# Local attention rebuilt around TensorE masking and row-tiled scores, with the dispatch's head reordered

**Profiler page.** One profiled execution on the slowest core, in us unless ns is written; L12 is line 12 of the kernel. 1 busy time (PEld: TensorE's weight loads), 2 busy tenths in 40 slices (PEclk: granted clock), 3 DMA queues, 4 the chain that ended last, 5 costly groups with the idle time before them and its releaser, 6 DMA issues. The chain is left out here.

```text
span 1388.5 us, 21094 instructions
## 1 busy us (share of the span) xinstructions
PE 1043.6 (75%) x5585; PEld 807.7 (58%) x5585; DVE 971.1 (70%) x2954; ACT 642.1 (46%) x1121; POOL 908.1 (65%) x618
## 2 busy tenths in 40 slices
PE   7222308995566657999999986996899999987787
PEld 4000008995455546777777764665777777775554
DVE  6777506776444448998999982666999999984465
ACT  3222103442222226667767662435766676673332
POOL 1777763444777748998988870216989889982210
PEclk9555557998555559999999996998999999998899
DMA  9931117774221200000000000000000000000001
GB/s 273 270 102 50 51 47 181 250 247 131 53 51 53 51 23 1 1 0 0 0 0 0 0 1 0 1 0 1 1 1 0 0 0 0 0 1 0 8 23 31
DMA packets 82607, 66.08 MB, mean 48 GB/s; under 512 B 21394, under 2 KB 69756, under 8 KB 82556
## 3 DMA queue, kind: packets, MB, share of 16 engines
q1 hardware_dynamic: 74220, 48.49, 12.3%
q0 software_dynamic: 8192, 16.76, 4.3%
q10 hardware_dynamic: 144, 0.25, 0.1%
HBM read 33.84 MB, written 31.65 MB: 47 GB/s over the span
## 5 line engine op out<-in xcount | busy, mean ns | idle before, releaser
L959 POOL TENSOR_TENSOR at_rn<-at_ss,at_minus_half 128x16 f32<-128x16 f32 x64 | 242.3, 3786 | 57.3 <-DVE at_ss L1205 54.9
L289 POOL DMA_INDIRECT xbuf<-ds_x1tok,ds_dest x128 | 130.1, 1017 | 74.8 <-issue 39.9
L774 POOL DMA_INDIRECT rc_rows<-obuf,r_ix x128 | 123.5, 964 | 48.1 <-issue 38.7
L968 POOL TENSOR_TENSOR at_qn<-at_t 128x1024 f32<-128x1024 f32 x62 | 148.5, 2395 | 0.0
L1027 PE MATMUL at_p_s<-at_kT,at_qT 128*128 128x256 f32 x512 | 136.8, 390 | 8.4 <-ACT at_kT L1137 4.9
L972 POOL TENSOR_TENSOR at_qn<-at_qn,at_rn 128x1024 f32<-128x1024 f32 x62 | 135.9, 2192 | 8.9
L1044 PEld LDWEIGHTS at_p_o<-at_vaug,at_prT 128*128 128x128 f32 x1024 | 130.0, 193 | 14.0 <-ACT at_prT L1148 9.2
L1143 ACT ACTIVATE at_pr<-at_sm 128x512 f32<-128x512 f32 x128 | 80.7, 630 | 124.1 <-DVE at_sm L1241 123.1
L1044 PE MATMUL at_p_o<-at_vaug,at_prT 128*128 128x65 f32 x1024 | 130.7, 271 | 7.4 <-ACT at_prT L1148 4.1
L1234 DVE CUSTOM_DVE_ANT_0 at_sm<-at_p_s,r_mask 128x128 f32<-128x128 f32 x512 | 117.6, 285 | 22.2 <-issue 22.0
L881 ACT ACTIVATE rc_hr<-rc_p_w,r_bias 128x32 f32<-128x32 f32 x128 | 36.8, 288 | 139.7 <-PE rc_p_w L864 139.7
(11 more groups left out here) (222 smaller groups left out, 2699.4 us busy)
## 6 DMA issues: line engine op xcount, KB each, us to landing
xbuf<-ds_zero SPq DMA_DIRECT2D x5, 2048.0 KB, 17.3
ex_xe<-xbuf SPq DMA_DIRECT2D x32, 320.0 KB, 3.1
obuf<-ex_oe SPq DMA_DIRECT2D x32, 320.0 KB, 2.3
ex_we<-in_L_ffn_w SPq DMA_DIRECT2D x96, 64.0 KB, 2.6
ds_xtok<-in_x SPq DMA_DIRECT2D x4, 512.0 KB, 5.9
xbuf<-ds_x1tok,ds_dest POOLq DMA_INDIRECT x128
r_xc<-in_x SPq DMA_DIRECT2D x4, 512.0 KB
rc_rows<-obuf,r_ix POOLq DMA_INDIRECT x128, 2.5
```

What stands on the lines that cost most here:

```text
L289: pool.indirect_dma_start(xbuf, bass.IndirectOffsetOnAxis(ap=dest[:, b, k:k + 1], axis=0), x1tok[:, b, :], None, bounds_check=SLOTS - 1, o ...
L774: pool.indirect_dma_start(rows[:, u, k, :], None, obuf, bass.IndirectOffsetOnAxis(ap=r.ix[:, c, k:k + 1], axis=0)).then_inc(s_g[u], 16)
L959: pool.tensor_tensor(rn[:, u, :], ss[:, u, :], minus_half[:, :], ALU.pow).then_inc(s_rn, 1)
L968: pool.tensor_tensor(qn[:, u, :], t1[:, u, :], t2[:, u, :], ALU.add).then_inc(s_add, 1)
```

**Old kernel.**

- median of 3 runs: 1388.0 us (1383.68 to 1389.27)
- the profiled execution's own time: 1390.23 us
- its span: 1388.5 us
- mean granted TensorE clock: 0.851
- busy: TensorE products / weight loads: 1043.6 us (75%) / 807.7 us (58%)
- busy: VectorE / ScalarE / GpSimd: 971.1 (70%) / 642.1 (46%) / 908.1 us (65%)

**Task.**

```python
h = shift_token(x)                               # second half of the features moved by one token
q, k, v = jnp.split(h @ wqkv, 3, axis=-1)        # 8 heads of 64
q, k = l2norm(q) * qs, l2norm(k) * ksc           # t / clip(norm(t), 1e-12)
q, k = rotary_xpos(q, k)
sim = jnp.einsum('bhwid,bhwjd->bhwij', bq * 8.0, bk)
sim = jnp.where((i < j) | (i > j + 64) | (j == -1), -finfo.max, sim)
out = jnp.einsum('bhwij,bhwjd->bhwid', softmax(sim), bv)
x = x + out @ wo
```

**Patch.** The mask goes into PSUM first, as a product of an identity and the mask in bfloat16, and the scores are accumulated on top, two heads at a time in the upper and lower 64 rows of TensorE's array, into two PSUM banks. VectorE takes a plain maximum and subtracts it straight from PSUM. The reciprocal norms are made on VectorE, for two tiles at once, from an integer start value in nine short steps spread between other work. GpSimd takes over the cosine product, ScalarE the rounding of the input. Each tile is projected and added by itself. In the dispatch the gates are spread by transposes of a broadcast column, and only the first group is gated ahead of the routing loop; the rest, and the shared expert, are interleaved.

```diff
@@ dispatch: TensorE
             def gates(j):
-                pe.wait_ge(s_diag, j + 1)
...
-                pe.matmul(p_b[:, j % 2, :], ones, diag[:, 4 * j:4 * j + 4, :].rearrange("p b d -> p (b d)"),
-                          start=True, stop=True).then_inc(s_b, 1)
+                for i in range(4):
+                    t = pe.transpose(p_s[:, 128 * i:128 * i + 128],
+                                     g1T[:, 4 * j + i:4 * j + i + 1].to_broadcast([D, N]), ident)
+                t.then_inc(s_b, 1)
...
+            gates(0)
+            tokens_T(0)
+            logits(0)
+            gates(1)
             pe.wait_ge(s_sw, 48)
             for g in range(NG):
+                if g + 1 < NG:
+                    tokens_T(g + 1)
+                    logits(g + 1)
+                if g + 2 < NG:
+                    gates(g + 2)
+                if g >= 1:
+                    shared_out(g - 1)
...
@@ dispatch: VectorE
-            spread(0)
-            spread(1)
-            for j in range(J):
-                if j + 2 < J:
-                    spread(j + 2)
...
+            gated(0)
...
                 dve.tensor_tensor(sc[:, :, :], logits, wide(r1[:, :, 0], E), ALU.subtract).then_inc(s_sub, 1)
+                if g + 1 < NG:
+                    gated(g + 1)
+                if g >= 1:
+                    shared_expert(g - 1)
...
@@ attention: GpSimd
-                pool.tensor_tensor(rn[:, u, :], ss[:, u, :], minus_half[:, :], ALU.pow).then_inc(s_rn, 1)
...
+            def rotate_cos(b, u):
...
+                pool.tensor_tensor(qn[:, u % AU, :].rearrange(view, w=2, h=HEADS), raw[:, u % 2, :].rearrange(view, w=2, h=HEADS),
+                                   tcos[:, :, None, :].to_broadcast([N, 2, HEADS, DH]), ALU.mult).then_inc(s_t1, 1)
...
@@ attention: TensorE
-            def scores(b, r):
...
-                for c in range(2):
-                    m = pe.matmul(p_s[r][:, 256 * c:256 * c + 256], qT[:, 2 * r + c, :],
-                                  kT[:, 2 * r + c, :, :].rearrange("p j n -> p (j n)"), start=True, stop=True)
-                m.then_inc(s_S[r], 1)
+            def scores(b):
+                for p in range(2):
+                    wait(pe, s_sub[p], b)
+                    pe.matmul(p_s[p][:, :], r.ident_h[:, :], r.mask_h[:, None, :].to_broadcast([N, 4, N]),
+                              start=True, stop=True, skip_group_check=True)
                 wait(pe, s_Tqc, b + 1)
+                wait(pe, s_Tkc, b + 1)
+                for c in range(4):
+                    for p in range(2):
+                        rows = slice(DH * p, DH * p + DH)
+                        m = pe.matmul(p_s[p][:, 128 * c:128 * c + 128], qT[rows, c, :], kT[rows, c, :],
+                                      start=False, stop=True, skip_group_check=True)
+                m.then_inc(s_S, 1)
...
-                    m = pe.matmul(p_v[:, :], wo[:, c, :], oT[:, c, :, :].rearrange("p b n -> p (b n)"),
-                                  start=(c == 0), stop=(c == 3))
+                    m = pe.matmul(p_v[:, 0:N], wo[:, c, :], oT[:, c, :], start=(c == 0), stop=(c == 3))
                 m.then_inc(s_wo, 1)
...
+            for b in range(4):
                 project_qk(b, b)
                 project_v(b, b, 0)
...
+                    scores(b)
                     if exists(b - 1):
+                        transpose_o(b - 1, b + 4 if exists(b + 3) else B)
+                    if exists(b + 4):
+                        project_qk(b + 4, u)
                     if exists(b - 1):
+                        out_project(b - 1)
                     transpose_p(b, LO)
+                    if exists(b + 4):
+                        project_v(b + 4, u, b)
+                    output(b, u, LO)
+                    transpose_p(b, HI)
                     if exists(b + 1):
+                        transpose_q(b + 1, u + 1)
+                        transpose_k(b + 1, u + 1)
+                    output(b, u, HI)
...
@@ attention: VectorE
-                for j in range(4):
-                    m = dve.tensor_tensor_reduce(out=sm[r][:, j, :], in0=p_s[r][:, 128 * j:128 * j + 128], in1=mask[:, :],
-                                                 scale=1.0, scalar=3 * MASKED, op0=ALU.add, op1=ALU.max,
-                                                 accum_out=mx[:, r, j:j + 1])
...
+            def rsqrt(y, step, last_ss, last_qn):
...
+                if step == 1:
+                    ins = dve.tensor_scalar(ya[:, :].bitcast(I32), ny[:, :].bitcast(I32), -0.5, RSQRT_START, ALU.mult, ALU.add)
...
+            def largest(b, p):
+                wait(dve, s_S, b + 1)
+                dve.tensor_reduce(mx[:, p, :], p_s[p][:, :].rearrange("p (c n) -> p c n", c=4), X, ALU.max).then_inc(s_mx[p], 1)
...
+            def below_max(b, p):
+                wait(dve, s_mx[p], b + 1)
+                wait(dve, s_P[p], b)
+                dve.tensor_tensor(sm[p][:, :, :], p_s[p][:, :].rearrange("p (c n) -> p c n", c=4),
+                                  mx[:, p, :, None].to_broadcast([N, 4, N]), ALU.subtract).then_inc(s_sub[p], 1)
...
```

More of the change, by code:

```diff
@@ L156, in parts @@
         self.center = sb("center", [D, D])
+        self.ident_h, self.mask_h = (ctx.enter_context(nc.sbuf_tensor(f"r_{n}", [N, N], BF16)) for n in ("ident_h", "mask_h"))
     def load(self, q, a, sem):
@@ L305, in _, with copy_x1T, copy_z @@
             act.activation(warm[:, 2:3], warm[:, 0:1], ACT.Exp)
-            def exp(g):
+            def copy_x1T(j):
+                act.wait_ge(s_t, j + 1)
+                act.activation(x1T[:, 4 * j:4 * j + 4, :], p_t[:, 1, :].rearrange("p (b n) -> p b n", b=4),
+                               ACT.Copy).then_inc(s_x1T, 1)
+            def copy_z(j):
+                act.wait_ge(s_zo, j + 1)
+                act.activation(zT[:, :, 4 * j:4 * j + 4].rearrange("p n b -> p b n"),
+                               p_t[:, 0, :].rearrange("p (b n) -> p b n", b=4), ACT.Copy).then_inc(s_zc, 1)
+            copy_x1T(0)
+            for g in range(NG):
                 act.wait_ge(s_sub, g + 1)
                 act.activation(sc[:, :, :], sc[:, :, :], ACT.Exp).then_inc(s_exp, 1)
-            for j in range(J):
[L311 to L316, removed]
+                if g + 1 < NG:
+                    copy_x1T(g + 1)
                 if g >= 1:
-                    exp(g)
+                    copy_z(g - 1)
                 act.wait_ge(s_zh, g + 1)
@@ L356, in logits, with shared_out @@
                 pe.wait_ge(s_x1T, j + 1)
+                if j >= 2:
+                    pe.wait_ge(s_sub, j - 1)
                 for i in range(4):
-                    to = p_l[:, 4 * j + i, :] if j > 0 else p_s[:, E * i:E * i + E]
-                    m = pe.matmul(to, x1T[:, 4 * j + i, :], wgT[:, :], start=True, stop=True)
+                    m = pe.matmul(p_l[:, j % 2, E * i:E * i + E], x1T[:, 4 * j + i, :], wgT[:, :], start=True, stop=True)
                 m.then_inc(s_l, 1)
-            for j in range(5):
-                gates(j)
+            def shared_out(j):
+                pe.wait_ge(s_zm, j + 1)
+                if j >= 1:
+                    pe.wait_ge(s_zc, j)
+                pe.matmul(p_t[:, 0, :], sw[:, 2, :], zh[:, :], start=True, stop=True).then_inc(s_zo, 1)
+            gates(0)
             tokens_T(0)
-            gates(5)
-            tokens_T(1)
             logits(0)
[L368 to L373, removed]
+            gates(1)
             pe.wait_ge(s_sw, 48)
             for g in range(NG):
+                if g + 1 < NG:
[5 more added lines that the diff above has]
+                    shared_out(g - 1)
                 pe.wait_ge(s_M, g + 1)
@@ L387, in _ @@
                 pe.matmul(p_b[:, 1, :], sw[:, 1, :], tokens, start=True, stop=True).then_inc(s_zh, 1)
[L388 to L391, removed]
+            shared_out(NG - 1)
         @block.vector
@@ L413, in _, with gated @@
             dve.wait_ge(s_gs, 1)
[L414 to L418, removed]
-            spread(0)
-            spread(1)
-            for j in range(J):
-                if j + 2 < J:
-                    spread(j + 2)
+            dve.tensor_scalar(g1T[:, :], gateT[:, :], 1.0, None, ALU.add).then_inc(s_g1, 1)
+            def gated(j):
                 bs = slice(4 * j, 4 * j + 4)
@@ L793, in _ @@
             dve.tensor_copy(r.center[:, :], r.cm[:, 0:128])
+            dve.tensor_copy(r.ident_h[:, :], ident)
+            dve.tensor_copy(r.mask_h[:, :], r.mask[:, :])
             dve.memset(xl[D // 2:D, :, 0:1], 0.0)
@@ L884, in _ @@
             turns(act, T, turn)
+AU = 4
+LO, HI = 0, 1
+RSQRT_START = 519526879.0
+RSQRT_SCALE = 3.375 * 3.375
 def exists(b):
     return not isinstance(b, int) or 0 <= b < B
[L891 to L898, removed]
 def attention_phase(nc, r, layer, xl):
@@ L915, in attention_phase @@
         sq = kit.sb("sq", [N, 2 * INNER])
[L916 to L918 removed]
+        minus_half = kit.sb("minus_half", [N, 32])
```

(246 more changed lines are left out.)

231 lines of the change are left out of this document (73 added, 158 removed).

**After the run.** Change in run time: +8.2%.

The changed kernel takes 1501.9 us (1499.4 to 1503.3, 4 runs) against 1386.3 us for the kernel before (the median of 4 runs): a ratio of 1.082, 95% interval 1.080 to 1.085. The profiled execution has a span of 1497.6 us at a mean granted clock of 0.832.

A forecast was written before the change was run, and what follows sets the result against it. Three engines bind attention almost equally before the change, TensorE after it. From 1388 us, 45 us come off over 64 attention tiles and 8 us in the dispatch: 1335 us, range 1297 to 1372.

The forecast's parts named there:

- GpSimd from 9.1 to about 7.7 us a tile: Attention tiles: GpSimd loses the 3.78 us power and gains the 2.38 us cosine product, 9.1 to about 7.7 us.
- VectorE at 7.5 us a tile with nine short steps: Attention tiles: VectorE loses masked maximum, cosine product and cast, gains plain maxima and nine short steps per two tiles: 7.5 us.
- The strongest way to slower: Attention scores: half-height passes don't overlap, TensorE's tile grows to 10.6 us, giving 1418 us; chance of slower overall 0.08.
- A tile at 9.3 us: Steady attention: with overlapping halves TensorE falls slightly under 9.1 busy us, few gaps; 10.0 becomes 9.3 us, saving 45 us.
- Dispatch 8 us earlier: Head of the dispatch: seven gatings and the diagonals leave it, so GpSimd's scatters start 8 us earlier.

**Why the prediction was wrong.**

The prediction was 1335 us, faster; the time was 1501.9 us, 8% slower. **The main cause is one small VectorE instruction.** The reciprocal norms are made in nine short steps on VectorE. Step 3 of them, a 128x32 product that takes 0.18 to 0.19 us alone, stood between the reciprocal and the division of the attention output, and there took 2.30 us, because GpSimd's 2.35 us add had started 0.09 us before it. TensorE needs the division, and waited 2.0 us in 28 of the 64 tiles. With the division put ahead of that step, and nothing else changed, the kernel took 1409.1 us: 93 us of the 116 us lost. With a like product placed in the same way in the other tiles it took 1591.9 us, 90 us more.

Of the 93 us, 28 waits of 2.0 us make 57. Most of the other 36 us go with TensorE's clock: behind such a wait the granted clock fell to 0.52 for some 7 us (704 to 711 us), and the score products took up to 2.08 us instead of 1.16. Behind 18 of the 28 waits they took 1.6 us or more. Two tiles took 22.69 us where the clock stayed up (609.72 to 632.41 us) and up to 24.91 us where it fell (632.41 to 657.32). The twelve pairs of tiles from 562.82 to 848.26 us, eight of them slow, took 13.2 us more than twelve pairs of 22.69; at that rate 18 slow pairs cost about 30 us, an estimate. With the division first the clock stood at 1.00 in steady attention.

Point by point:

- **GpSimd from 9.1 to about 7.7 us a tile: right.** Its four instructions a tile sum to 2.35 + 2.38 + 1.90 + 0.63 = 7.3 us.
- **VectorE at 7.5 us a tile with nine short steps: this step failed.** It added up durations, as if an instruction took the same beside any other, and asked only for VectorE's sum, not for who stands behind a step in its queue. VectorE was busy 8.7 us a tile (208.7 us in the 24 tiles from 562.82 to 848.26 us). The trace of before warned of it: the limit from below of the sums of squares, a 128x16 operation, took 0.17 us at best but 0.63 at the median, and the rounding of the input 0.22 at best and 0.91 at the median. From 550 to 840 us each of these long ones ended within 0.1 us behind a GpSimd operation of 128x1024, as the second pair of lines from the trace of before shows. The power that the change removed held nobody, as the first pair shows: the two sine products behind it took 1.26 us together, their plain length, and so did all 28 pairs of them from 550 to 840 us.

```profile
640.36 3.82 POOL L959 TENSOR_TENSOR at_rn<-at_ss,at_minus_half 128x16 f32<-128x16 f32 x1
641.42 1.26 DVE L1217 TENSOR_TENSOR at_t<-at_raw,r_tsin 128x512 f32<-128x512 f32 x2
...
644.83 2.38 POOL L968 TENSOR_TENSOR at_qn<-at_t 128x1024 f32<-128x1024 f32 x1
646.38 0.92 DVE L1225 CAST at_h_high<-xl 128x128 fp32r x1
```

  So the change took a GpSimd operation that held nobody off VectorE's way and put one that does, the 2.38 us cosine product, beside VectorE's sine products. One of them had never taken over 0.71 us before; it took up to 2.89 us after, and in about half of the odd tiles the two together took about 2.5 us instead of 1.26.
- **The strongest way to slower was sought in the wrong place.** It was that the score products, which use only half the height of TensorE's array, might not overlap in pairs. They do: 16 of them, 0.27 us each, pass in 1.16 us, one every 0.06 us, while the eight full-height ones of the output projection, 128 columns too, need 1.05 us, one every 0.11. Scores and mask products together take 1.7 us a tile, against 2.1 us for the scores before. The Trainium skill (TensorE: Matmul & The Clock Gate, section on packing small matmuls) says that products in distinct row groups run concurrently; this trace agrees.
- **A tile at 9.3 us, since TensorE would have few gaps: wrong even without the hold.** With the division put first two tiles take 20.57 us (703.97 to 724.54), 10.3 each, against 10.0 before. TensorE's busy time did not fall, 89.04 us in 100, or 9.16 a tile, and it still idles 1.1 us a tile. It waits for the addition of each single tile's projection to x (0.4 us a tile), for the division (0.4) and for the copy of the transposed probabilities (0.3). With the mask products left out as well, 34 us less in TensorE's queue brought 17.6 us. Relieving VectorE and GpSimd bought nothing here: TensorE's own 9.16 us and these waits fill the tile.
- **Dispatch 8 us earlier: right in kind**, 7.0 us at the first scatter and 5.5 us at the end of the recurrence. The rest was not followed up.

Open is the origin of the 21 us by which the kernel with the division first still trails the one before (1409.1 to 1388.4 us in the same comparison). The 0.3 us more a tile make about 19 us over 64 tiles, an estimate; they were not split further between the per-tile projection, the new order and the phases' heads and tails.

**What to carry to other kernels.**

A VectorE instruction is not priced by its size alone. If it reads two SBUF tensors, look at which GpSimd operation starts just before it, whether that one holds VectorE (here the 1024-wide products and adds did, the power did not), and who stands behind it in VectorE's queue: a tiny step between two instructions that TensorE waits for can cost a whole GpSimd operation, and some clock on top. Filling small dependent steps into gaps is safe only behind what another engine waits for, not ahead of it.

**What the runs showed of the hardware.**

- A VectorE operation with two SBUF inputs that started behind one of GpSimd's 1024-wide products or adds was held until that ended. A 128x32 product took 2.30 us when it started 0.09 us behind a 2.35 us add, 1.85 us when 0.55 us behind, 0.16 us when it started 0.01 us ahead, and 0.19 us with the add out of the way. VectorE operations on PSUM inputs ran at their plain length beside GpSimd (the subtraction of the maximum, 0.69 us). The Trainium skill (SBUF — State Buffer, section SBUF: two separate sides) says that a pair of ports is shared between GpSimd and VectorE, the latter in operations with two SBUF inputs among others, that whichever starts first has it for its whole instruction and that the other is blocked meanwhile; these four cases agree.
- Two cases in the trace of before go beyond these four. GpSimd's 3.8 us power, 128x16 with both inputs in SBUF, held nobody: sine products with two SBUF inputs that started 1.0 us behind it took 1.26 us for two, their plain length. There the measurement differs from that rule, and it decides. And an operation with one SBUF input can be held too: the rounding of the input took 0.92 us instead of 0.22 and ended 0.09 us behind GpSimd's add.
- After a wait of 2.0 us TensorE's granted clock dropped to the lower level for up to some 7 us in 18 of 28 cases, and in the others the score products behind it kept their 1.16 us: at 704.27 us the eight output products took 1.94 us, and 1.08 us at 729.18, both behind the same wait. The mean granted clock was 0.52 from 704 to 711 us and 1.00 from 729 to 736 us.
